# Scores and score maxima in two 64-row groups of TensorE, a key stack without zeros, and VectorE's routing and collection steps in other slots

## The chip, the core and the metric

One core of a Trainium2 chip runs the whole program in one launch. The metric is device microseconds (us) for one execution. Engines are named TensorE (PE in the rows; PEld is its weight load), VectorE (DVE), ScalarE (ACT), GpSimd (POOL) and SyncE (SP, which issues transfers here). `L218` is line 218 of the kernel before.

## The reference, cut to what matters

Input `x` is 16 x 512 x 128 in float32. Two layers follow each other, and every block is normalised in front and behind and added to `x`:

```python
x = x + ln(attn0(ln(x)))    # 16 heads of 8; k and v from a small latent through gelu; causal softmax
x = x + ln(ffn0(ln(x)))     # norm + mixing, then top-2 of 8 experts (128 -> 512 -> 128)
x = x + ln(attn1(ln(x)))    # 16 heads of 8; causal softmax with ALiBi slopes
x = x + ln(ffn1(ln(x)))     # top-2 of 14 experts (128 -> 256 -> 128), weights renormalised
```

The attention is exact: for every query the maximum over its allowed keys is taken before the exponential. A head has 8 channels only, so one matmul of scores contracts little.

## The kernel before, in words

The program runs attention 0 over all 16 batches, then the experts of layer 0, then attention 1, the experts of layer 1, and a last pass. The change lies in the two attention stages (and in what they need at the start).

**Stacks.** Queries and keys are held in bfloat16 as three parts whose products add up to float32 precision: six terms of 8 channels, plus rows for the slopes and for the negated maximum, make 64 rows for a head. Two heads (`half` 0 and 1) share the 128 partitions: `q_stack` has half 0 in rows 0 to 63 and half 1 in rows 64 to 127. `k_stack` has a plane for each half, in which the other half's 64 rows are zeros, so that a 128-row matmul against the shared queries gives one head. The zeros are set once in each layer by two memsets of VectorE (L598, L599), and SyncE's first stack load waits for them (L777).

**A batch is 16 slots.** Each engine has its own instruction queue, written out in the same order by `attention_tensor`, `attention_vector`, `attention_scalar`, `attention_gpsimd` and `attention_sync`. Iteration `n` of `sweep` treats several batches at once: scores, exponentials and weighting of batch n; maxima of batch n+1; projections of batch n+2; output and residual of n-1; norm, router logits of n-2; routing choice, ranks and row scatter of n-3; and, in layer 1, the collection of layer 0's expert outputs for batch n+3. Nothing is reordered at run time: an engine that waits holds back all that is queued behind it.

In a slot TensorE runs, in this order: `scores(slot, 0)`; a maximum group; now and then a small step; `scores(slot, 1)`; a second maximum group; `weigh` of the slot before (values, in four 32-column strips side by side); a third group (in slots 1, 5, 9, 13 ahead of `weigh`); and a small step on the bank `misc` (projections, transposes, router). One `scores` call is four matmuls, for each half a causal mask of 128 columns (L178) and the scores of up to 512 columns (L180). There are 32 such calls and 44 maximum groups in a batch. A maximum group is one mask (L213) and one to four matmuls (L218) into one of two banks of `m_ps`; VectorE reduces the bank (L493), and the group after next waits for that reduction. ScalarE takes the exponential from `s_ps` (L377).

VectorE's other steps stand after the maxima of a slot: `choose` in slot 5 (softmax sum, top two, one-hot), `split_max` in slots 7 and 15, `take_ranks` and `place` in slot 7, the residual in slot 11, `collect_sum` in slots 11 and 13 (the second with the statistics), `collect_add` in slot 15 (normalise and add). GpSimd scatters one of eight row groups in each slot from 8 on.

Of the kernel before, what the change touches and what calls it, by code (L numbers as in the profile page):

```python
# [12 lines left out]
P = 128  # L13
# [6 lines left out]
NB = 3  # L20
# [6 lines left out]
MAX_GROUPS = [(qt, h0, n) for qt, n in ((0, 4), (1, 2), (2, 1), (3, 1)) for h0 in range(0, 8, n)]  # L27
# [21 lines left out]
class Attention:  # L49
# [9 lines left out]
    def __init__(self, stack, ctx, nc, x_sb):  # L59
# [3 lines left out]
        def sem(name):  # L63
# [5 lines left out]
        self.k_stack = sb("k_stack", [P, NB, 2, PAIRS, T], BF16)  # L69
# [42 lines left out]
        (self.x_ready, self.xn_eps, self.y_eps, self.v_zeroed, self.v_set, self.rows_set, self.rows_written) = (sem(name) for name in  # L112
            "x_ready xn_eps y_eps v_zeroed v_set rows_set rows_written".split())
# [29 lines left out]
def attention_tensor(pe, nc, A, W, R, Q=None):  # L143
# [6 lines left out]
    def body(n, turn):  # L150
# [14 lines left out]
        def scores(slot, half_of_quad):  # L165
# [36 lines left out]
        def max_group(ph, g):  # L202
# [5 lines left out]
            if begun(count - 1):  # L208
# [92 lines left out]
        for slot in range(SLOTS):  # L301
# [48 lines left out]
            if slot == 11 and isinstance(n, int) and n == -2:  # L350
                pe.wait_ge(A.v_set, layer + 1)
# [125 lines left out]
def attention_vector(dve, nc, A, W, R, Q=None):  # L477
# [5 lines left out]
    def body(n, turn):  # L483
# [66 lines left out]
        for slot in range(SLOTS):  # L550
# [45 lines left out]
            if slot == 1 and isinstance(n, int) and n == -2:  # L596
# [12 lines left out]
            if slot in (11, 13) and has(n + 3) and layer == 1:  # L609
                collect_sum(dve, nc, Q, W, n + 3, parts=((slot - 11) // 2,))  # L610
# [8 lines left out]
def attention_gpsimd(pool, nc, A, W, R, Q=None):  # L619
# [4 lines left out]
    def body(n, turn):  # L624
# [34 lines left out]
        for slot in range(SLOTS):  # L659
# [5 lines left out]
            if slot == 1 and isinstance(n, int) and n == -2:  # L665

                g_.memset(A.v_aug[:, :, :, :, :], 0.0).then_inc(A.v_zeroed, 1)
                pool.wait_ge(A.v_zeroed, layer + 1)
# [26 lines left out]
            if slot >= 8 and has(n - 3):  # L695
                scatter(pool, nc, R, W, n - 3, cur, slot - 8)
# [6 lines left out]
def attention_sync(sp, nc, A, W, R, Q, X):  # L703
# [4 lines left out]
    def body(n, turn):  # L708
# [61 lines left out]
        if has(n + 2):  # L770
# [5 lines left out]
            if isinstance(n, int) and n == -2:  # L776
                sp.wait_ge(A.rows_set, layer + 1)  # L777
            for half in range(2):
                rows = slice(64 * half, 64 * half + 64)
                sp.dma_start(A.q_stack[rows, new, :, :], W.stack_dram[0, :, half]).then_inc(A.stack_loaded, 16)  # L780
                sp.dma_start(A.k_stack[rows, new, half, :, :], W.stack_dram[1, :, half]).then_inc(A.stack_loaded, 16)
# [142 lines left out]
class RouteVector:  # L924
# [48 lines left out]
    def choose(self, b):  # L973
# [10 lines left out]
        v.tensor_tensor(prob, prob, spread(R.sum[:, :], 2, [P, TT, E]), ALU.mult).then_inc(R.choice_step, 1)  # L984
        dve.wait_ge(R.choice_step, step + 3)
# [8 lines left out]
        last.then_inc(R.choice_step, 1)  # L994
        dve.wait_ge(R.choice_step, step + 5)
# [207 lines left out]
def collect_sum(dve, nc, R, W, b, buf=0, use=None, parts=(0, 1)):  # L1203
# [5 lines left out]
    if parts[0] == 0:  # L1209
        dve.wait_ge(R.got_loaded[buf], 16 * (use + 1))  # L1210
        dve.wait_ge(R.kept_loaded[buf], 16 * (use + 1))
    for j in parts:
        for t in range(TT):
            last = v.scalar_tensor_tensor(kept[:, t, :], got[:, t, j, :], R.weight[:, b * TT + t, j:j + 1],
                                          kept[:, t, :], ALU.mult, ALU.add)
        last.then_inc(R.got_step, 1)
        dve.wait_ge(R.got_step, step + 1 + j)
    if parts[-1] < TOP - 1:
        return
    if R.layer == 1:  # L1220
        v.tensor_scalar(kept[:, :, :], kept[:, :, :], 100.0, -100.0, ALU.min, ALU.max).then_inc(R.got_step, 1)
        dve.wait_ge(R.got_step, step + TOP + 1)
# [4 lines left out]
def collect_add(dve, nc, R, A, b, buf=0):  # L1227

    step = (COLLECT_STEPS + R.layer) * b + 3 + R.layer
# [3 lines left out]
    dve.wait_ge(R.got_step, step + 1)  # L1233
# [549 lines left out]
def sandwich(nc, x, consts, weights, out):  # L1783

    with ExitStack() as ctx:  # L1785
# [11 lines left out]
        def constant(name, ap, rows=None):  # L1797
# [8 lines left out]
        (W.ident, W.ident16, W.causal, W.before, W.ones16, W.ones32) = (constant(name, consts[name]) for name in  # L1806
            "ident ident16 causal before ones16 ones32".split())
# [37 lines left out]
        W.experts_full, W.experts_folded, W.experts_numbered = sem("experts_full"), sem("experts_folded"), sem("experts_numbered")  # L1845
# [193 lines left out]
```

## Time and profile before

| what | value |
|---|---|
| runs | 2636.69, 2639.1, 2645.12 us; median 2639.1 us |
| profiled execution | 2641.44 us, of it 2639.6 us from the first to the last instruction |
| granted TensorE clock, mean | 0.925 |
| busy over the span | PE 79%, PEld 51%, DVE 66%, ACT 55%, POOL 41% |
| attention 0, attention 1 (all batches) | about 100 to 956 us and 1417 to 2250 us of the span |

A window's row gives each engine's busy time in that stretch, then the granted clock, the DMA share and the rate. A timeline row gives start, duration, engine, line, operation, output and inputs, shape, how many like it in a row, and in brackets the idle time before it and what ended it. A matmul's duration holds its way through the array, so several overlap; the distance from one start to the next is what it occupies.

### The profile page before, as it was taken

Reading aid. Unit: us, or ns where it says so; the run is one execution under the profiler, and the core shown is the slowest. Engines: PE = TensorE matmul, PEld = TensorE weight load, DVE = VectorE, ACT = ScalarE, POOL = GpSimd, SP = SyncE. Lnnn points to the kernel's source line nnn. Section 1 sums busy time; section 2 is a strip of 40 time slices with the busy share of each in tenths; the row PEclk is TensorE's granted clock in tenths of the full one; section 3 lists DMA queues with packets and bytes.
Section 4 is the critical chain, followed back from the end, with each engine's and each line's share of the span. In section 5 each row is a group of like instructions: output and inputs, shape, how many; then the busy total and the mean of one; then the engine's idle time right before and its main releaser. Section 6 shows DMA issues by size and latency. Waiting matters only on the chain. (4 is left out here: it accounts for less than half of the span.)

```text
span 2639.6 us, 62820 instructions
## 1 busy us (share of the span) xinstructions
PE 2090.8 (79%) x17788; PEld 1338.7 (51%) x17788; DVE 1752.2 (66%) x5211; ACT 1459.1 (55%) x3386; POOL 1088.8 (41%) x1245
## 2 busy tenths in 40 slices
PE   2799999898999965999818998888888898269940
PEld 1355545554555535999704554544444554157730
DVE  3677777777777733555448878787877875335558
ACT  0366666665666641777503565655655556246644
POOL 1112434433444355777622123333333332456665
PEclk9899999999999975999958999999999999579975
DMA  6233223332223231222333433443333420323345
GB/s 151 58 97 81 71 71 94 88 99 72 71 83 90 53 97 43 69 68 69 72 96 92 105 91 94 108 110 96 87 91 102 113 78 23 107 74 88 87 131 174
DMA packets 212522, 233.89 MB, mean 89 GB/s; under 512 B 30572, under 2 KB 191916, under 8 KB 204012
## 3 DMA queue, kind: packets, MB, share of 16 engines
q1 hardware_dynamic: 192236, 193.55, 28.2%
q0 software_dynamic: 17792, 36.76, 4.4%
q8 instruction: 130, 2.13, 0.4%
q14 instruction: 124, 1.02, 0.1%
q10 hardware_dynamic: 2240, 0.44, 0.1%
HBM read 127.98 MB, written 103.72 MB: 88 GB/s over the span
## 5 line engine op out<-in xcount | busy, mean ns | idle before, releaser
L493 DVE TENSOR_REDUCE neg_max<-m_ps 128x1 f32<-128x384 f32 (+3 forms) x1408 | 861.5, 638 | 334.3 <-PE m_ps L218 321.4
L377 ACT ACTIVATE probs<-s_ps 128x1024 f32<-128x1024 f32 (+3 forms) x1024 | 693.3, 702 | 434.9 <-PE s_ps L180 426.8
L218 PE MATMUL m_ps<-k_stack,q_stack 128*128 128x128 bf16 (+3 forms) x2048 | 514.2, 306 | 0.0
L180 PE MATMUL s_ps<-q_stack,k_stack 128*128 128x512 bf16 (+3 forms) x2048 | 505.7, 302 | 0.0
L213 PE MATMUL m_ps<-causal_sb,ident_sb 128*128 128x128 bf16 (+2 forms) x1408 | 353.2, 251 | 165.8 <-DVE neg_max L493 104.6
L178 PE MATMUL s_ps<-ident_sb,causal_sb 128*128 128x128 bf16 x2048 | 410.4, 221 | 30.1 <-ACT probs L377 19.5
L196 PE MATMUL o_ps<-probs,v_aug 128*32 128x512 f32 (+3 forms) x4096 | 383.2, 446 | 0.5 <-issue 0.4
L1456 POOL DMA_INDIRECT token_out<-x_out,x_ids x278 | 298.4, 1074 | 154.7 <-issue 88.4
L1196 POOL DMA_INDIRECT sorted_in<-route_rows,route_row x256 | 255.9, 1000 | 195.5 <-DVE route_row L1041 112.6
L1390 ACT ACTIVATE x_hidden<-s_ps,x_tile 128x128 f32<-128x128 f32 x828 | 242.8, 366 | 123.8 <-PE s_ps L1357 85.9
L213 PEld LDWEIGHTS m_ps<-causal_sb,ident_sb 128*128 128x128 bf16 x1408 | 137.8, 98 | 313.9 <-DVE neg_max L493 239.4
L178 PEld LDWEIGHTS s_ps<-ident_sb,causal_sb 128*128 128x128 bf16 x2048 | 197.4, 99 | 116.9 <-ACT probs L377 59.5
L180 PEld LDWEIGHTS s_ps<-q_stack,k_stack 128*128 128x128 bf16 x2048 | 201.4, 98 | 94.8 <-issue 11.9
L1357 PE MATMUL s_ps<-x_rows_t,x_tile 128*128 128x128 f32 x1656 | 246.7, 286 | 2.8 <-POOL x_tile L1450 1.2
L218 PEld LDWEIGHTS m_ps<-k_stack,q_stack 128*128 128x128 bf16 x2048 | 194.2, 100 | 73.2 <-issue 6.4
L1367 PE MATMUL m_ps<-x_tile,x_hidden 128*128 128x128 f32 x1656 | 231.0, 275 | 0.2 <-DVE x_out L1432 0.2
L1357 PEld LDWEIGHTS s_ps<-x_rows_t,x_tile 128*128 128x128 f32 x1656 | 210.1, 194 | 20.1 <-issue 4.8
L1367 PEld LDWEIGHTS m_ps<-x_tile,x_hidden 128*128 128x128 f32 x1656 | 208.3, 193 | 0.4 <-issue 0.4
L1430 DVE SCALAR_TENSOR_TENSOR x_ids<-x_rows,x_tile 128x1 uint32<-128x1 f32 x278 | 77.1, 277 | 131.1 <-PE m_ps L1367 124.8
L656 POOL TENSOR_TENSOR part<-rest,part 128x512 bf16<-128x512 f32 x64 | 73.8, 1154 | 206.7 <-DVE part L582 206.7
L196 PEld LDWEIGHTS o_ps<-probs,v_aug 128*32 128x32 f32 x4096 | 81.4, 108 | 111.4 <-issue 63.6
L1422 DVE COPY x_tile<-x_weights 128x643 f32 (+1 forms) x139 | 87.7, 631 | 72.1 <-issue 71.3
(212 smaller groups left out, 2857.8 us busy)
## 6 DMA issues: line engine op xcount, KB each, us to landing
q_stack<-stack_dram SPq DMA_DIRECT2D x64, 512.0 KB
k_stack<-stack_dram SPq DMA_DIRECT2D x64, 512.0 KB
stack_dram<-part SPq DMA_DIRECT2D x64, 384.0 KB
x_rows<-sorted_in SPq DMA_DIRECT2D x278, 65.0 KB
stack_dram<-part SPq DMA_DIRECT2D x64, 256.0 KB
stack_dram<-part SPq DMA_DIRECT2D x64, 128.0 KB
route_shared<-token_out SPq DMA_DIRECT2D x16, 512.0 KB, 4.3
last_got_sb<-token_out SPq DMA_DIRECT2D x16, 512.0 KB, 4.1
```

The lines of the kernel that those rows point to most:

```text
L178: mm(bank[:, 0:P], W.causal[:, :], W.ident16[:, :], start=True, stop=False, skip_group_check=True)
L180: last = mm(bank[:, 0:T - kt * P], A.k_stack[:, cur, half, pair, kt * P:(kt + 1) * P], A.q_stack[:, cur, pair, kt * P:T], start=False, sto ...
L196: last = mm(W.o_ps[32 * c:32 * c + 32, kt * P:T], A.v_aug[:, buf, kt, 4 * j + c, :], A.probs[:, g % 4, half, 0:T - kt * P], start=(kt == 0 ...
L213: mm(bank[:, :, keys - P:keys], W.ident16[:, :], W.causal[:, :].unsqueeze(1).to_broadcast([P, heads, P]), start=True, stop=False, skip_gro ...
L218: last = mm(bank[:, h - h0, :], A.q_stack[:, nxt, pair, qt * P:(qt + 1) * P], A.k_stack[:, nxt, half, pair, 0:keys], start=False, stop=(h ...
L377: do(A.probs[:, g % 4, :, 0:T - kt * P], W.s_ps[:, 2 * (g % 2):2 * (g % 2) + 2, 0:T - kt * P], ACT.Exp, scale=SCALE).then_inc(A.probs_read ...
L493: v.tensor_reduce(A.neg_max[:, ph, qt, h0:h0 + heads], W.m_ps[:, g % 2, 0:heads * (qt + 1) * P].rearrange("p (h k) -> p h k", h=heads), AX ...
L1196: pool.indirect_dma_start(W.sorted_in, bass.IndirectOffsetOnAxis(ap=R.row[:, turn, t, j:j + 1], axis=0), R.rows[:, turn, t, :], None).then ...
L1357: last = mm(W.s_ps[:, i, f * P:(f + 1) * P], X.tile[:, (k + 1) % 8, f * P:(f + 1) * P], X.rows_t[:, i, :], start=True, stop=True)
L1367: last = mm(W.m_ps[:, i, 0:C], X.hidden[:, (k - 1) % 4, f * P:(f + 1) * P], X.tile[:, (k - 1) % 8, F + f * C:F + (f + 1) * C], start=(f == ...
L1390: last = nc.scalar.activation(X.hidden[:, (k + 1) % 4, f * P:(f + 1) * P], W.s_ps[:, i, f * P:(f + 1) * P], func, bias=X.tile[:, (k + 1) % ...
L1456: pool.indirect_dma_start(W.token_out, bass.IndirectOffsetOnAxis(ap=X.ids[:, b:b + 1], axis=0), X.out[:, b, :], None).then_inc(X.out_writt ...
```

## The change

- `k_stack` loses the planes with zeros: both halves lie in one plane, each in its own 64 rows. The memsets and the wait for them go.
- In `scores` the mask of each half becomes two matmuls of 64 rows and 64 columns, and the scores use 64 rows; the order is mask part 0 of half 0 and half 1, mask part 1 of both, scores of both. Halves sit in different row groups and write different banks.
- In `max_group` the mask becomes two matmuls of 64 columns for each head, all in the 64 rows of the group's half. `MAX_GROUPS` alternates between the halves.
- `choose` is cut into `share` (slot 2), `pick` (slot 4) and `choose` (slot 5). `place` goes from slot 7 to 9, and the scatter starts in slot 9, with two in slot 15. `collect_sum` goes to slots 8 and 12, its statistics to 13, the normalisation from 15 to 14; the addition stays in 15.
- Two masks are loaded or made at the start (four small comparisons and one product on VectorE).

```diff
-        self.k_stack = sb("k_stack", [P, NB, 2, PAIRS, T], BF16)
+        self.k_stack = sb("k_stack", [P, NB, PAIRS, T], BF16)
...
+MAX_GROUPS = [(qt, h0 + 4 * half, n) for qt, n in ((0, 4), (1, 2), (2, 1), (3, 1)) for h0 in range(0, 4, n)
+              for half in range(2)]
...
+            banks = [W.s_ps[:, 2 * (g % 2) + half, :] for half in range(2)]
+            for part in range(2):
+                for half in range(2):
+                    rows = slice(64 * half, 64 * half + 64)
+                    mm(banks[half][:, 64 * part:64 * part + 64], W.later_keys[rows, part, :], W.ident16[rows, rows],
+                       start=part == 0, stop=False, skip_group_check=True)
             for half in range(2):
-                bank = W.s_ps[:, 2 * (g % 2) + half, :]
-                mm(bank[:, 0:P], W.causal[:, :], W.ident16[:, :], start=True, stop=False,
-                   skip_group_check=True)
-                last = mm(bank[:, 0:T - kt * P],
-                          A.k_stack[:, cur, half, pair, kt * P:(kt + 1) * P],
-                          A.q_stack[:, cur, pair, kt * P:T], start=False, stop=True, skip_group_check=True)
+                rows = slice(64 * half, 64 * half + 64)
+                last = mm(banks[half][:, 0:T - kt * P],
+                          A.k_stack[rows, cur, pair, kt * P:(kt + 1) * P],
+                          A.q_stack[rows, cur, pair, kt * P:T], start=False, stop=True, skip_group_check=True)
...
-            mm(bank[:, :, keys - P:keys], W.ident16[:, :],
-               W.causal[:, :].unsqueeze(1).to_broadcast([P, heads, P]), start=True, stop=False,
-               skip_group_check=True)
+            rows = slice(64 * (h0 // 4), 64 * (h0 // 4) + 64)
+            for part in range(2):
+                at = keys - P + 64 * part
+                mm(bank[:, :, at:at + 64], W.earlier_queries[rows, part, :],
+                   W.ident16[rows, rows].unsqueeze(1).to_broadcast([64, heads, 64]), start=part == 0, stop=False,
+                   skip_group_check=True)
             for h in range(h0, h0 + heads):
-                half, pair = h // 4, 4 * ph + h % 4
-                last = mm(bank[:, h - h0, :], A.q_stack[:, nxt, pair, qt * P:(qt + 1) * P],
-                          A.k_stack[:, nxt, half, pair, 0:keys], start=False,
+                pair = 4 * ph + h % 4
+                last = mm(bank[:, h - h0, :], A.q_stack[rows, nxt, pair, qt * P:(qt + 1) * P],
+                          A.k_stack[rows, nxt, pair, 0:keys], start=False,
                           stop=(h == h0 + heads - 1), skip_group_check=True)
...
-                v.memset(A.k_stack[64:P, :, 0, :, :].bitcast(F32), 0.0)
-                v.memset(A.k_stack[0:64, :, 1, :, :].bitcast(F32), 0.0).then_inc(A.rows_set, 1)
+            if slot == 2 and has(n - 3):
+                route.share(n - 3)
+            if slot == 4 and has(n - 3):
+                route.pick(n - 3)
             if slot == 5 and has(n - 3):
                 route.choose(n - 3)
-            if slot == 7 and has(n - 3):
+            if slot == 9 and has(n - 3):
                 route.place(n - 3, cur)
...
-            if slot in (11, 13) and has(n + 3) and layer == 1:
-                collect_sum(dve, nc, Q, W, n + 3, parts=((slot - 11) // 2,))
+            if slot in (8, 12) and has(n + 3) and layer == 1:
+                collect_sum(dve, nc, Q, W, n + 3, j=(slot - 8) // 4)
+            if slot == 13 and has(n + 3) and layer == 1:
+                collect_stats(dve, nc, Q, n + 3)
+            if slot == 14 and has(n + 3) and layer == 1:
+                collect_normalise(dve, nc, Q, n + 3)
...
-            if slot >= 8 and has(n - 3):
-                scatter(pool, nc, R, W, n - 3, cur, slot - 8)
+            if slot >= 9 and has(n - 3):
+                scatter(pool, nc, R, W, n - 3, cur, slot - 9)
+            if slot == SLOTS - 1 and has(n - 3):
+                scatter(pool, nc, R, W, n - 3, cur, TOP * TT - 1)
```

## Rows read from the trace of the kernel before

**Rows 1.** Windows: the two attention stages; columns as named above

```profile
100.50:956.00 855.50, 778.42 (x6930) 432.92 (x6928) 608.76 (x1686) 541.98 (x1103) 310.94 (x386) 0.99 0.29 77
1417.00:2250.00 833.00, 735.44 (x6720) 415.60 (x6718) 641.97 (x1808) 500.10 (x1064) 254.17 (x300) 0.98 0.34 90
```

**Rows 2.** Windows: one batch of each stage, first score matmul to the next batch's

```profile
536.81:591.89 55.08, 50.47 (x453) 28.30 (x450) 41.34 (x118) 35.26 (x73) 22.75 (x28) 1.00 0.31 84
2005.97:2060.47 54.50, 46.87 (x437) 26.73 (x434) 43.98 (x128) 32.19 (x70) 18.77 (x23) 1.00 0.38 100
```

**Rows 3.** Waits of the whole span: total, times, longest

```profile
ACT probs L377 <- PE s_ps L180: 426.8, 311, 7.6
DVE neg_max L493 <- PE m_ps L218: 321.4, 457, 18.6
```

**Rows 4.** Timeline of TensorE, attention 0, slots 11 and 12

```profile
523.86 0.33 PE L218 MATMUL m_ps<-k_stack,q_stack 128*128 128x384 bf16 x1
524.12 1.16 PE L277 MATMUL misc<-wku_sb,gelu 64*128 64x128 f32 x8
525.21 0.23 PE L178 MATMUL s_ps<-ident_sb,causal_sb 128*128 128x128 bf16 x1
525.27 0.38 PE L180 MATMUL s_ps<-q_stack,k_stack 128*128 128x512 bf16 x1
...
525.76 0.22 PE L213 MATMUL m_ps<-causal_sb,ident_sb 128*128 128x128 bf16 x1
525.82 0.33 PE L218 MATMUL m_ps<-k_stack,q_stack 128*128 128x384 bf16 x1
525.98 0.22 PE L178 MATMUL s_ps<-ident_sb,causal_sb 128*128 128x128 bf16 x1
```

**Rows 5.** Timeline of TensorE, attention 0, slot 7: five small rank matmuls

```profile
564.31 0.19 PE L1144 MATMUL misc<-route_chosen,before_sb 128*128 128x32 bf16 x1
...
564.45 0.22 PE L178 MATMUL s_ps<-ident_sb,causal_sb 128*128 128x128 bf16 x1
```

**Rows 6.** Timeline of TensorE, attention 0: where it waits in one batch

```profile
542.78 0.28 PE L213 MATMUL m_ps<-causal_sb,ident_sb 128*128 128x256 bf16 x1 [1.09 <-DVE neg_max L493]
...
555.72 0.44 PE L287 MATMUL misc<-ident_sb,heads_out 128*128 128x128 f32 x2 [1.09 <-ACT full L408]
...
566.61 0.49 PE L1111 MATMUL misc<-mix_sb,route_turned 128*128 128x128 f32 x2 [1.02 <-DVE route_rank L1023]
...
575.23 0.23 PE L178 MATMUL s_ps<-ident_sb,causal_sb 128*128 128x128 bf16 x1 [0.44 <-ACT probs L377]
```

**Rows 7.** Windows of 2 us, attention 0: the end of the stack loads

```profile
590.00:592.00 2.00, 2.00 (x26) 1.20 (x25) 1.53 (x4) 0.77 (x2) 0.00 (x0) 1.00 0.04 12
```

**Rows 8.** Timeline of TensorE, attention 1: where it waits in one batch

```profile
2010.07 0.28 PE L213 MATMUL m_ps<-causal_sb,ident_sb 128*128 128x256 bf16 x1 [1.60 <-DVE neg_max L493]
...
2038.02 0.28 PE L213 MATMUL m_ps<-causal_sb,ident_sb 128*128 128x256 bf16 x1 [2.69 <-DVE neg_max L493]
...
2050.61 0.23 PE L213 MATMUL m_ps<-causal_sb,ident_sb 128*128 128x128 bf16 x1 [0.66 <-DVE neg_max L493]
```

**Rows 9.** Timeline of VectorE in the same batch: steps that the change moves

```profile
2007.11 1.11 DVE L919 TENSOR_SCALAR route_shared<-route_shared,route_got_mean_var,route_got_rstd 128x128 f32<-128x128 f32 x4
2008.72 0.69 DVE L1235 TENSOR_TENSOR x_sb<-x_sb,route_shared 128x512 f32 x1 [0.50 <-DVE route_shared L919]
...
2035.71 0.27 DVE L1032 TENSOR_TENSOR route_hot_rank<-route_hot,route_rank 128x112 f32<-128x112 f32 x1
...
2037.07 0.17 DVE L1044 TENSOR_TENSOR route_seen<-route_seen,route_new 128x14 bf16<-128x14 bf16 x1
...
2048.75 1.13 DVE L1214 SCALAR_TENSOR_TENSOR route_shared<-route_shared,weight 128x128 f32<-128x128 f32 x4
```

**Rows 10.** Timeline of VectorE at the start of attention 1

```profile
1352.98 5.18 DVE L599 MEMSET k_stack<- 64x6144 f32 x1 [1.32 <-issue]
1358.09 0.35 DVE L582 CAST part<-rest 128x512 bf16<-128x512 f32 x1
```

More of the change, by code:

```diff
@@ L780, in body @@
                 sp.dma_start(A.q_stack[rows, new, :, :], W.stack_dram[0, :, half]).then_inc(A.stack_loaded, 16)
-                sp.dma_start(A.k_stack[rows, new, half, :, :], W.stack_dram[1, :, half]).then_inc(A.stack_loaded, 16)
+                sp.dma_start(A.k_stack[rows, new, :, :], W.stack_dram[1, :, half]).then_inc(A.stack_loaded, 16)
     spare = W.sorted_in[R.n * REGION:R.n * REGION + R.n * P, :].rearrange("(e p) c -> p e c", p=P)
@@ L971, in logits, with share @@
                                 ALU.add).then_inc(R.less_ready, 1)
-    def choose(self, b):
+    def share(self, b):
         dve, nc, R = self.dve, self.nc, self.R
@@ L984, in choose, with pick @@
         v.tensor_tensor(prob, prob, spread(R.sum[:, :], 2, [P, TT, E]), ALU.mult).then_inc(R.choice_step, 1)
+    def pick(self, b):
+        dve, nc, R = self.dve, self.nc, self.R
+        v, E = nc.vector, R.n
+        step = self.CHOICE_STEPS[R.layer] * b + 1
         dve.wait_ge(R.choice_step, step + 3)
@@ L994, in choose @@
         last.then_inc(R.choice_step, 1)
+    def choose(self, b):
+        dve, nc, R = self.dve, self.nc, self.R
+        v, E = nc.vector, R.n
+        step = self.CHOICE_STEPS[R.layer] * b + 1
         dve.wait_ge(R.choice_step, step + 5)
@@ L1200, with collect_sum @@
 COLLECT_STEPS = 4
-def collect_sum(dve, nc, R, W, b, buf=0, use=None, parts=(0, 1)):
+def collect_sum(dve, nc, R, W, b, j, buf=0, use=None):
     v = nc.vector
@@ L1208, in collect_sum, with collect_stats @@
     use = b if use is None else use
-    if parts[0] == 0:
+    if j == 0:
         dve.wait_ge(R.got_loaded[buf], 16 * (use + 1))
         dve.wait_ge(R.kept_loaded[buf], 16 * (use + 1))
[L1212 to L1219, printed above, removed]
+    else:
+        dve.wait_ge(R.got_step, step + j)
+    for t in range(TT):
+        last = v.scalar_tensor_tensor(kept[:, t, :], got[:, t, j, :], R.weight[:, b * TT + t, j:j + 1],
+                                      kept[:, t, :], ALU.mult, ALU.add)
+    last.then_inc(R.got_step, 1)
+def collect_stats(dve, nc, R, b, buf=0):
+    kept = R.kept[buf]
+    step = (COLLECT_STEPS + R.layer) * b
+    dve.wait_ge(R.got_step, step + TOP)
     if R.layer == 1:
-        v.tensor_scalar(kept[:, :, :], kept[:, :, :], 100.0, -100.0, ALU.min, ALU.max).then_inc(R.got_step, 1)
+        nc.vector.tensor_scalar(kept[:, :, :], kept[:, :, :], 100.0, -100.0, ALU.min, ALU.max).then_inc(R.got_step, 1)
         dve.wait_ge(R.got_step, step + TOP + 1)
@@ L1224, in collect_sum, with collect_normalise @@
                    step + TOP + 1 + R.layer, R.got_var)
-def collect_add(dve, nc, R, A, b, buf=0):
-    step = (COLLECT_STEPS + R.layer) * b + 3 + R.layer
+def collect_normalise(dve, nc, R, b, buf=0):
     kept = lambda t: R.kept[buf][:, t, :]
@@ L1232, in collect_add @@
     tiles_normalise(nc, kept, kept, R.got_mean_var, R.got_rstd).then_inc(R.got_step, 1)
-    dve.wait_ge(R.got_step, step + 1)
+def collect_add(dve, nc, R, A, b, buf=0):
+    dve.wait_ge(R.got_step, (COLLECT_STEPS + R.layer) * (b + 1))
     rows = A.x[:, bass.ds(b * TT, TT), :]
@@ L1904, in _ @@
             pe.wait_ge(W.folded, 1)
+            pe.wait_ge(masks_made, 1)
             for layer in range(2):
@@ L1929, in _ @@
             dve.wait_ge(W.folded, 1)
+            for half in range(2):
+                rows = slice(64 * half, 64 * half + 64)
+                for part in range(2):
+                    mark = nc.vector.tensor_scalar(W.earlier_marks[rows, part, :], W.numbers[rows, 0:P], W.partition[rows, 0:1],
+                                                   float(64 * (part - half)), ALU.subtract, ALU.is_lt)
+            mark.then_inc(marks_made, 1)
+            dve.wait_ge(marks_made, 1)
+            nc.vector.tensor_scalar(W.earlier_queries[:, :, :], W.earlier_marks[:, :, :], NEG, None,
+                                    ALU.mult).then_inc(masks_made, 1)
             R[1].kept = bufs["kept"]
```

24 lines of the change are left out of this document (13 added, 11 removed).

## The prediction

> **What bounds the kernel now.** I read the windows first. The two attention stages take 855.5 and 833.0 of the 2639.6 us [rows 1], 64% of the span, and only they change, beside the start of each. TensorE is busy 91% and 88% of them, VectorE 71% and 77%. Those are averages over sixteen batches with a lead-in and a tail, so I go on to one batch. A batch lasts 55.08 us in layer 0 and 54.50 us in layer 1; TensorE is busy for 50.47 and 46.87 us of them, VectorE for 41.34 and 43.98 us, ScalarE for 35.26 and 32.19 us [rows 2]. No engine fills the batch. The waits show why: ScalarE waits 426.8 us in all for scores and VectorE 321.4 us for a bank of maxima [rows 3], so the readers of PSUM are often early. Yet the timeline shows TensorE waiting at the same few places of every batch, 1.09, 1.09, 1.02 and 0.44 us in the batch of layer 0 [rows 6] and 1.60, 2.69 and 0.66 us in that of layer 1 [rows 8]. The kernel is bound by a chain that changes hands: in most slots by what TensorE issues, in a few by a step of VectorE or ScalarE. A shorter TensorE is worth something only in the former; a moved VectorE step only in the latter.
>
> **The pair of scores.** One call of `scores` at 512 columns now occupies 0.55 us, from 525.21 to 525.76 [rows 4]: 0.06 for a mask, the columns of the scores, and that again. At 2.4 GHz, the granted clock being 1.00 in the batch [rows 2], the columns and masks of the shorter calls make 0.44, 0.33 and 0.22 us. Halves in separate rows may run side by side. No row shows 64-row matmuls of bf16 in two groups, so the price has bounds. Lower: they don't overlap, columns are the same, gain 0. Nearest row for a small matmul: five with stationaries of their own leave within 0.14 us, 25 to 28 ns each [rows 5]. So four masks cost 0.10, the two scores their columns once (0.213 us for 512) and one more start of 0.025: 0.34, 0.29, 0.23, 0.18 us. That saves 0.21, 0.15, 0.09, 0.04; with eight calls of each length, 3.9 us a batch if all counted. Upper: masks too run side by side, 0.06 for four, and the second score starts at once: 0.19 saved on average, 6.0 us a batch. I take the middle price, which comes from the nearest row.
>
> The Trainium skill ("TensorE: Matmul & The Clock Gate", section "Measured speedup vs the span model") puts about 4 ns between the starts of matmuls in different tiles of the array. By that figure the upper end would hold, and the sum below would be some 22 us lower; no 64-row pair in this trace shows it.
>
> **Switches.** Where TensorE passes from 128 rows to 64 and back, the trace has a price: ahead of the 64-row projection a matmul of 384 columns occupies 0.26 us (523.86 to 524.12), ahead of a 128-row one 0.16 us (525.82 to 525.98) [rows 4]. So a switch costs 0.10 us. Small steps with 128 rows now stand between 64-row scores, maxima and values: I count 18 new switches a batch in layer 0 and 20 in layer 1, at most 1.8 and 2.0 us. The lower bound is 0, if the row's 0.10 belongs to the float32 step and not to the rows; I take 0.10.
>
> **Maxima.** Each of 44 groups gets one matmul more with half the columns: same columns, same time. Alternating halves let two groups in a row overlap in slots 1, 5, 9 and 13 where the bank is free: a few tenths.
>
> **Sum for a batch of layer 0.** VectorE keeps nearly the same work here, and stretches that another engine ends keep their length: up to slot 1 (means and reductions, wait 1.09), slots 3 to 5 (ScalarE, 1.09), up to slot 8 (ranks, 1.02), slots 9 and 10 (ScalarE, 0.44) [rows 6], and the logits in slot 14. By where these waits lie, 14 of 32 calls are on the path: 4, 2, 3 and 5 of the four lengths, -0.84 - 0.30 - 0.27 - 0.20 = -1.6. Nine switches lie there, +0.9; overlapped maxima -0.27; `place` no longer ahead of a maximum -0.2. Together -1.2 us.
>
> **Sum for a batch of layer 1.** Here VectorE's steps decide. Slot 0: the normalisation takes 1.11 us, the addition follows 0.50 later [rows 9], and TensorE's 1.60 us wait [rows 8] follows these; with the normalisation in slot 14, -1.45. Slots 1 to 5: calls less switches, -0.5. Slots 6 and 7: `choose` in three parts delays no maximum as long, -0.7. Slot 8: TensorE waits 2.69 us [rows 8] behind `place`, about 1.5 us from 2035.71 to 2037.24 [rows 9], and what precedes it; -2.2. Slots 8 and 9 now hold one `collect_sum`, 1.13 us [rows 9], and `place`: +0.4, because TensorE arrives earlier too. Slots 10 to 12: the wait of 0.66 behind the old sum goes, -0.7. Slots 13 to 15: statistics and normalisation, 1.1 us, land here: +0.8. Together -4.35.
>
> **Starts.** In layer 1 the two memsets of 5.18 us [rows 10] hold the cast behind them until 1358.09; without them the first stack goes some 6 us earlier. In layer 0 they lie in a longer lead-in: I take -2, and +1 for making the masks, which TensorE's first attention step waits for. If the loads of the first batch hid them, nothing comes of it; that is 7 us.
>
> **What stays covered.** The stack loads carry the same bytes (the zeros were never loaded); their share has fallen to 0.04 two microseconds ahead of the next batch's first maximum [rows 7], and the slots behind their start shrink by less than 1.4 us. If that cover went, they would be late next. GpSimd's first scatter now waits for `place` two slots later; behind it in GpSimd's queue stand the deviation for the statistics and the output rows, some 3 us later, with consumers in slots 11 and 12, some 5 us behind. In slot 14 VectorE waits for GpSimd's deviation; behind that stand the reductions of slot 15, for which TensorE would wait. I cost both at 0.
>
> **Total.** Layer 1: 13 full batches by -4.3 is -56, the other three -2 each. Layer 0: 14 by -1.2 is -17, the two last, emptier ones -2.5 each. Starts -7. Together -91. The profiled execution took 2641.4 us and the median of the runs is 2639.1, 2.3 less; so 2550, or 2548 on the median's scale. With the upper price of a pair, -112: 2527. I predict 2540, between them. With the price of switches at 0 and at twice 0.10, the likeliest case spans 2500 to 2585.
>
> **Rivals.**
> A, TensorE sets the whole batch: all 32 calls count, 4 us in both layers (-128), and half of the waits of layer 1 go too (-2.4 by 16, -38): 2473. For it: its busy time of 50.5 and 46.9 us [rows 2]. Against: the waits of layer 0 [rows 6] stay. 0.15.
> B, the readers of PSUM are the bound: VectorE, busy 44 of 54.5 us, takes up what TensorE gives, and only the moved steps and the starts count, -3 by 15 and -7: 2588. For it: waits on the reductions [rows 8]. Against: VectorE itself waits 321.4 us for maxima [rows 3]. 0.15. In "TensorEngine Tiling (Array Packing)", section "PSUM Bottleneck", the Trainium skill says that tiling speeds TensorE but not the emptying of PSUM, which would give this case.
> C, the row groups don't run side by side (a change that doesn't do what it says): calls gain nothing, switches stay. Layer 0 +0.7 by 14, layer 1 -3 by 13, starts -7: 2603. 0.12.
> D, on the other side: loads of weights are not hidden any more. A call has six instead of four and a maximum group one more. A load is busy 432.92 us / 6928 = 62 ns on average [rows 1]. If all were exposed, a call would take 6 by 0.062 + 0.13 = 0.51 us against 0.385, +0.12 a call, and a group 0.06 more; with 14 calls and 22 groups on the path in layer 0, all of them and -3 for the moves in layer 1, 16 x 3.0 + 16 x 3.5 - 7 = +97: about 2736. It decides from about 45 ns a load. Against it: five matmuls with their loads in 0.14 us [rows 5]. 0.06.
> The forecast has 0.52.
>
> **Chances and range.** What a measurement can tell from no change is about 0.3%, 8 us. Faster come the forecast, A, B and C but for a share of the last, 0.88; within 8 us 0.05; slower D and the tail of C, 0.07. The range 2465 to 2615 takes in A, B and C and leaves out D and the tails.
>
> **What would show it.** In the profile after: the pair at 512 columns from 0.55 to 0.34 us; two scores starting about 0.03 apart; 0.10 more ahead of a 128-row small step; the waits of 1.60 and 2.69 us gone, new ones in slots 9 and 14; layer 0's batch near 54 us, layer 1's near 50. The prediction is wrong if halves start one after the other's columns, if switches cost several tenths, or if layer 0 gains several us, which would mean that its waits were consequences of a late TensorE.

## The result and the profile after

The changed kernel takes 2634.35 us (median of 12 runs, 2629.78 to 2640.95), the kernel before 2642.66 us in the same rounds. The ratio is 0.9969, 95% interval 0.9958 to 0.998: some 8 us faster, where 2540 us and a range of 2465 to 2615 were forecast. The profiled execution has a span of 2636.6 us.

The first line to read is that of the core: its span and the mean clock that TensorE was granted, 0.925 before.

```profile
core 0: 2636.6 us, clock 0.878
```

The windows of the two attention stages and of one batch of each layer, with the columns of [rows 1] and [rows 2]:

```profile
107.50:982.00 874.50, 726.13 (x8623) 376.30 (x8623) 610.69 (x1688) 540.35 (x1104) 308.94 (x385) 0.92 0.29 75
1446.00:2247.50 801.50, 670.66 (x8409) 346.59 (x8407) 645.02 (x1808) 494.44 (x1064) 256.49 (x301) 0.92 0.35 94
...
783.95:838.95 55.00, 45.92 (x561) 24.16 (x557) 41.25 (x118) 34.98 (x73) 22.65 (x28) 0.94 0.33 85
2019.60:2070.60 51.00, 42.81 (x549) 22.35 (x541) 44.03 (x128) 31.80 (x71) 18.57 (x22) 0.93 0.39 107
```

Attention 0 became longer, 874.5 for 855.5 us, attention 1 shorter, 801.5 for 833.0, and both start later after what precedes them. The granted clock, 0.99 and 0.98 in [rows 1], is 0.92 in both. There are only two levels, 2.4 and 1.2 GHz, so 0.92 means that for 16% of these stages TensorE ran at 1.2 GHz. TensorE's busy time fell by 52 and 65 us all the same: the work did shrink, and the batch of layer 0 did not follow.

The totals of the waits, to be held against [rows 3]; the last row is 104.6 us in 143 waits before:

```profile
ACT probs L384 <- PE s_ps L184: 424.9, 306, 7.7
...
DVE neg_max L500 <- PE m_ps L225: 296.9, 301, 18.7
...
PE m_ps L220 <- DVE neg_max L500: 167.2, 204, 2.4
```

ScalarE waits as long as before. What changed sides is the bank of maxima: VectorE waits less for TensorE, and TensorE waits 63 us more for VectorE.

**One call of scores.** TensorE's timeline in attention 0, the start of slot 0 (four masks, two scores of 512 columns, the next step), as in [rows 4]:

```profile
783.95 0.23 PE L180 MATMUL s_ps<-ident_sb,later_keys_sb 64*128 64x64 bf16 x4
784.02 0.38 PE L184 MATMUL s_ps<-q_stack,k_stack 64*128 64x512 bf16 x2
784.24 0.38 PE L220 MATMUL m_ps<-ident_sb,earlier_queries_sb 64*128 64x256 bf16 x2
```

Four masks of 64 columns take 0.07 us, where 256 columns one after the other make 0.11 at 2.4 GHz, and two scores of 512 columns take 0.22 us, where the columns of one make 0.21. The call costs 0.29 us for 0.55 before. The halves do run side by side, masks too.

**Where TensorE waits in that batch**, to be held against [rows 6]:

```profile
786.45 0.28 PE L220 MATMUL m_ps<-ident_sb,earlier_queries_sb 64*128 64x128 bf16 x2 [0.64 <-DVE neg_max L500]
789.99 0.39 PE L220 MATMUL m_ps<-ident_sb,earlier_queries_sb 64*128 64x128 bf16 x2 [1.76 <-DVE neg_max L500]
...
804.83 0.66 PE L294 MATMUL misc<-ident_sb,heads_out 128*128 128x128 f32 x4 [1.31 <-ACT full L415]
...
815.07 1.16 PE L1134 MATMUL misc<-mix_sb,route_turned 128*128 128x128 f32 x8 [1.35 <-DVE route_rank L1046]
...
823.19 0.23 PE L180 MATMUL s_ps<-ident_sb,later_keys_sb 64*128 64x64 bf16 x4 [0.62 <-ACT probs L384]
```

All the waits of [rows 6] are there and each is longer, 1.76 for 1.09 at the head of the batch, and one of 0.64 has come in front. VectorE's timeline over the same stretch says why:

```profile
785.70 1.98 DVE L500 TENSOR_REDUCE neg_max<-m_ps 128x4 f32<-128x512 f32 x3 [0.17 <-DVE max_part L517]
787.60 0.86 DVE L534 BATCH_NORM_STATS2 stats<-x_sb 128x6 f32 x4
788.61 0.38 DVE L539 BATCH_NORM_AGGREGATE mean_var<-stats 128x2 f32<-128x6 f32 x4 [0.15 <-DVE stats L534]
...
789.25 1.29 DVE L500 TENSOR_REDUCE neg_max<-m_ps 128x2 f32<-128x512 f32 x2
```

VectorE works without a gap worth the name (0.17 us at most). TensorE, which reaches this place earlier, waits 2.40 us in the two rows for 1.09 before.

**What the clock does then.** Windows of 2 us in attention 1, in the first slots of the batch that starts at 2019.8:

```profile
2020.00:2022.00 2.00, 1.27 (x23) 0.93 (x18) 1.91 (x6) 1.02 (x1) 0.50 (x1) 1.00 0.11 35
2022.00:2024.00 2.00, 0.79 (x16) 0.42 (x13) 1.93 (x5) 0.56 (x3) 0.00 (x0) 1.00 0.01 4
2024.00:2026.00 2.00, 1.41 (x18) 0.60 (x15) 1.57 (x3) 2.00 (x8) 0.63 (x2) 0.75 0.66 175
2026.00:2028.00 2.00, 1.95 (x18) 0.80 (x22) 0.81 (x3) 2.00 (x4) 0.60 (x1) 0.50 0.67 223
2028.00:2030.00 2.00, 2.00 (x12) 0.71 (x4) 0.62 (x2) 0.33 (x1) 0.00 (x0) 0.50 0.09 22
```

TensorE waits for VectorE (busy for 2.06 of the first 4 us), the clock goes to 0.50, and the heavy slots 1 and 2 run at 1.2 GHz with TensorE fully busy, while VectorE is now the one that waits (0.62 of 2 us busy). Slot 1 of this layer (from its first mask to that of slot 2) takes 5.6 us in such batches, and 3.6 in the few in which the clock stayed up. In attention 0 the full batches with 3 to 7 us at the low clock last 53.6 to 55.3 us, away from the loop's return (taken up at the end), and those with 10 us and more 56.7 to 59.8.

### The profile page after: what moved, and what is told of

Read it like the earlier page. It is cut to its first block and busy times, and to the rows that moved or that the text cites. A ratio compares the mean times of both kernels' runs of the same rounds, so it can differ in the third digit from the quotient of the medians.

```text
span 2636.6 us, 69735 instructions
## 1 busy us (share of the span) xinstructions
PE 1983.6 (75%) x21244; PEld 1216.2 (46%) x21244; DVE 1741.0 (66%) x5212; ACT 1452.3 (55%) x3386; POOL 1087.6 (41%) x1245
## 5 line engine op out<-in xcount | busy, mean ns | idle before, releaser
L220 PE MATMUL m_ps<-ident_sb,earlier_queries_sb 64*128 64x64 bf16 (+2 forms) x2816 | 347.9, 215 | 228.9 <-DVE neg_max L500 167.2
L225 PE MATMUL m_ps<-k_stack,q_stack 64*128 64x128 bf16 (+3 forms) x2048 | 485.6, 327 | 0.0
L200 PE MATMUL o_ps<-probs,v_aug 128*32 128x512 f32 (+3 forms) x4096 | 426.9, 491 | 0.6
L220 PEld LDWEIGHTS m_ps<-ident_sb,earlier_queries_sb 64*128 64x128 bf16 x2816 | 215.8, 99 | 442.2 <-DVE neg_max L500 327.1
L184 PE MATMUL s_ps<-q_stack,k_stack 64*128 64x512 bf16 (+3 forms) x2048 | 398.4, 314 | 2.4 <-issue 2.4
L180 PE MATMUL s_ps<-ident_sb,later_keys_sb 64*128 64x64 bf16 x4096 | 326.5, 199 | 54.5 <-ACT probs L384 32.8
L180 PEld LDWEIGHTS s_ps<-ident_sb,later_keys_sb 64*128 64x128 bf16 x4096 | 194.8, 96 | 217.7 <-issue 117.7
L225 PEld LDWEIGHTS m_ps<-k_stack,q_stack 64*128 64x128 bf16 x2048 | 186.6, 103 | 6.1
L184 PEld LDWEIGHTS s_ps<-q_stack,k_stack 64*128 64x128 bf16 x2048 | 144.8, 98 | 3.4 <-issue 3.4
L1430 ACT ACTIVATE x_tile<-x_weights 128x643 f32 (+1 forms) x139 | 104.0, 748 | 56.6 <-DVE x_weights L1794 25.3
```

Of the source, the lines that this page charges most:

```text
L180: mm(banks[half][:, 64 * part:64 * part + 64], W.later_keys[rows, part, :], W.ident16[rows, rows], start=part == 0, stop=False, skip_group ...
L184: last = mm(banks[half][:, 0:T - kt * P], A.k_stack[rows, cur, pair, kt * P:(kt + 1) * P], A.q_stack[rows, cur, pair, kt * P:T], start=Fal ...
L200: last = mm(W.o_ps[32 * c:32 * c + 32, kt * P:T], A.v_aug[:, buf, kt, 4 * j + c, :], A.probs[:, g % 4, half, 0:T - kt * P], start=(kt == 0 ...
L220: mm(bank[:, :, at:at + 64], W.earlier_queries[rows, part, :], W.ident16[rows, rows].unsqueeze(1).to_broadcast([64, heads, 64]), start=par ...
L225: last = mm(bank[:, h - h0, :], A.q_stack[rows, nxt, pair, qt * P:(qt + 1) * P], A.k_stack[rows, nxt, pair, 0:keys], start=False, stop=(h ...
```

## The experiments

Theory 1: the row groups bring the granted clock down, and that costs about what they save. Two texts below split it by the cause: 1a, because TensorE has less to do and waits; 1b, because half of the rows stand idle in a matmul of 64 rows. Theory 2: the other engines bind, and the clock is a side effect. The ratios are to the kernel before, timed in the same rounds; the windows are 600 us inside attention 0 and 550 us inside attention 1 for each. First those of the changed kernel:

```profile
300.00:900.00 600.00, 495.27 (x5873) 259.74 (x5875) 432.65 (x1217) 368.50 (x770) 238.14 (x294) 0.92 0.32 84
1550.00:2100.00 550.00, 457.98 (x5664) 237.87 (x5662) 457.12 (x1301) 335.95 (x736) 188.27 (x221) 0.91 0.37 101
```

**The moves alone.** TensorE, the stack with its zeros and the order of the maxima are put back:

```diff
-                    mm(banks[half][:, 64 * part:64 * part + 64], W.later_keys[rows, part, :], W.ident16[rows, rows], ...
+                mm(bank[:, 0:P], W.causal[:, :], W.ident16[:, :], start=True, stop=False, ...
...
+                v.memset(A.k_stack[64:P, :, 0, :, :].bitcast(F32), 0.0)
```

> TensorE, the key stack with its zeros and the maxima's order as before; only VectorE's and GpSimd's steps in their new slots. Theory 1 (the 64-row matmuls let the granted clock fall, and that takes back what they and the moves save): the mean granted clock stays at 0.92 or more, layer 1's batch falls by 2 to 3 us from 54.5, layer 0's stays at 55, the time is 2590 to 2610. Theory 2 (the moves themselves bring nothing, because their new slots wait as long as the old ones did): 2630 to 2645 at the old clock.

```profile
300.00:900.00 600.00, 549.93 (x4916) 310.37 (x4919) 448.53 (x1270) 383.23 (x797) 241.65 (x300) 0.99 0.32 82
1550.00:2100.00 550.00, 497.25 (x4586) 284.00 (x4584) 464.93 (x1340) 339.43 (x742) 192.99 (x226) 0.99 0.38 103
```

2603.66 us, ratio 0.9861 (0.9844 to 0.9877), inside what theory 1 gave. The clock stays at 0.99; a batch lasts 54.4 us in layer 0 and 51.2 in layer 1, where it fell by 3.3, a little more than expected. So the moves are worth 36 us by themselves, and the row groups take 28 of them back (0.9969 less 0.9861).

**The row groups alone**, with VectorE's and GpSimd's steps in their old slots:

```diff
-            if slot == 9 and has(n - 3):
+            if slot == 7 and has(n - 3):
                 route.place(n - 3, cur)
...
```

> The row groups and the new stack, VectorE's and GpSimd's steps in their old slots. Theory 1 (clock): the mean granted clock is 0.89 or less, layer 0's batches differ by whether the clock falls in them, and the time is 2640 to 2690, no better than before. Theory 2 (the row groups gain, the moves lose): below 2620.

```profile
300.00:900.00 600.00, 500.65 (x5779) 265.84 (x5780) 425.18 (x1212) 364.62 (x763) 238.05 (x294) 0.89 0.31 82
1550.00:2100.00 550.00, 446.66 (x5103) 232.50 (x5104) 408.75 (x1169) 305.18 (x668) 165.59 (x197) 0.85 0.34 91
```

2708.94 us, ratio 1.0258 (1.0229 to 1.0287): 70 us slower than before, worse than theory 1's upper end. Behind VectorE's long old steps TensorE waits up to 3.5 us at a time (2.4 in the changed kernel), and in layer 1 the clock is lowest, 0.85. The two parts of the change do not add up: 36 us faster and 70 us slower by themselves, 8 us faster together.

**Masks over 128 rows**, in an otherwise changed kernel:

```diff
-            for part in range(2):
-                for half in range(2):
-                    mm(banks[half][:, 64 * part:64 * part + 64], W.later_keys[rows, part, :], W.ident16[rows, rows], ...
+            for half in range(2):
+                mm(banks[half][:, 0:P], W.causal[:, :], W.ident16[:, :], start=True, stop=False, ...
```

> The changed kernel with each mask written as before by one matmul of 128 rows; scores and maxima keep 64 rows and the side-by-side order, so a batch has 108 matmuls fewer. Theory 1 (clock): more of the array works in the light slots, the low-clock time in the attention stages (263 us) falls by a third or more, and the time is 2590 to 2630. Theory 2 (only TensorE's length counts, side-by-side masks save 0.04 us a call): 1 to 2 us more a batch, 2650 to 2680. Theory 3 (the longer instruction stream stalls TensorE where the loop goes back): the idle stretch at the loop's return is 2.5 to 3 us again instead of 4.6 to 6.2, which alone is worth about 11 us.

2881.26 us, ratio 1.0931 (1.0911 to 1.095). The times of both theories missed by 200 us or more. (The third, on the loop's return, is taken up below.) The timeline of attention 0 names the price that all had left out; the row under it is the window in attention 0:

```profile
600.54 0.27 PE L178 MATMUL s_ps<-ident_sb,causal_sb 128*128 128x128 bf16 x2
600.75 0.28 PE L182 MATMUL s_ps<-q_stack,k_stack 64*128 64x256 bf16 x2
600.96 0.23 PE L216 MATMUL m_ps<-causal_sb,ident_sb 128*128 128x128 bf16 x1
...
300.00:900.00 600.00, 587.31 (x4235) 266.86 (x4234) 394.13 (x1108) 340.81 (x694) 211.46 (x262) 0.93 0.27 72
```

Two masks of 128 columns occupy 0.21 us, where 256 columns at 2.4 GHz make 0.11: the passage to 64 rows costs 0.10. Two scores side by side, 256 columns each, occupy 0.21 for 0.11: the passage back costs 0.10 again. A batch has 76 such calls and groups, 152 passages: an estimate of 15 us of TensorE in each batch. That is the prediction's price of a switch, bound to the rows now and not to float32. In attention 0 TensorE was busy 587 of 600 us here (a passage counts as busy) and the clock still was 0.93, so low stretches don't need a long wait ahead of them.

**Added matmuls ahead of TensorE's waits.** They have weights of zero and are added onto the value bank, which they leave as it is:

```diff
+            if slot % TT == 1:
+                pe.wait_ge(A.quad_ready, TT * now + slot // TT)
+            for i in range(FILL[slot, place]):
+                mm(W.o_ps[:, :], W.zeros[0:128, :].bitcast(BF16)[:, 0:P], A.q_stack[0:128, cur, 0, :],
+                   start=slot % TT == 1, stop=False, skip_group_check=True)
```

> The changed kernel with 16 matmuls more a batch, 128 rows by 512 columns with weights of zero, added onto the value bank (the sums stay as they are) in slots 0, 1, 12, 13 and 14, ahead of places where TensorE waits 0.6 to 1.8 us. Theory 1 (clock): the granted clock stays high in slots 0 to 3, slot 1 takes 4.7 instead of 6.45 us in layer 0 and 3.6 instead of 5.6 in layer 1, and the time falls to 2560 to 2610 although TensorE has 3.4 us more to do in each batch. Theory 2 (the waits are what they are and the clock does not matter): 2640 to 2690.

```profile
300.00:900.00 600.00, 524.60 (x6178) 267.41 (x6178) 443.27 (x1254) 377.76 (x791) 242.95 (x301) 0.97 0.32 84
1550.00:2100.00 550.00, 474.04 (x5842) 242.23 (x5840) 460.53 (x1311) 334.17 (x732) 191.92 (x224) 0.98 0.38 103
```

2621.93 us, ratio 0.9927 (0.9909 to 0.9946). Slot 1 of layer 0 does fall from 6.45 to 4.80 us in most batches and the clock rises to 0.97 and 0.98, but in layer 1 the matmuls of slots 1 and 12 lay on the path (slot 1 still 5.4 us); the time lies between the two expectations. More work on TensorE made the kernel faster.

**The same on 64 rows** (the slices above end at 64):

> The filled kernel with its 16 added matmuls on 64 rows instead of 128, the same length. Theory 1a (idle time): the same clock and time as the filled kernel, 2615 to 2630. Theory 1b (rows): more low stretches, 2630 to 2645.

```profile
300.00:900.00 600.00, 522.73 (x6153) 268.93 (x6149) 439.40 (x1238) 376.14 (x787) 243.25 (x301) 0.95 0.32 84
1550.00:2100.00 550.00, 471.67 (x5872) 244.83 (x5864) 462.94 (x1316) 337.23 (x742) 187.40 (x221) 0.96 0.37 102
```

2625.85 us, ratio 0.9933 (0.9912 to 0.9955). TensorE is as busy as with 128 rows, the clock is lower in both layers, 0.95 and 0.96 for 0.97 and 0.98, and over the whole program it is 0.897 to 0.904 in the six runs of this kernel and 0.908 to 0.912 in the four of the other. That speaks for the rows. The time lies in the range that 1a gave, and the times of the two kernels are not told apart.

**Placed for each layer:**

```diff
+L0 = {(0,2):3, (1,2):4, (4,2):2, (5,0):2, (12,2):3, (13,2):2, (14,4):3}   # (slot, place): how many
+L1 = {(0,1):2, (0,2):4, (13,2):3, (14,4):3}
```

> The changed kernel with added matmuls placed for each layer: in layer 1 none in slots 1 and 12, where they lay on the path, and six in slot 0; in layer 0 four more in slots 4 and 5. Theory 1 (clock): layer 1's slot 1 falls from 5.36 to about 3.7 us, its batch to 49 to 50, layer 0's batch to 53.5 to 54, the time is 2575 to 2605. Theory 2 (VectorE and ScalarE bind, the clock is a side effect): 2615 to 2635.

2601.68 us, ratio 0.9844 (0.9821 to 0.9867). Layer 1's slot 1 takes 3.53 us in every batch, as theory 1 had it, the batch 49.0 to 52.1 us away from the loop's return; layer 0's is mostly 53.6 to 56.0, not as low as forecast. The added work, which can only cost TensorE time, goes with 33 us less (0.9969 less 0.9844) and with a clock of 0.97 in both windows. So the low clock costs at least those 33 us, more than the 28 that the row groups took back.

**No masks at all**, on 128 rows, with the moves:

```diff
-                mm(bank[:, 0:P], W.causal[:, :], W.ident16[:, :], start=True, stop=False, ...
...
-            mm(bank[:, :, keys - P:keys], W.ident16[:, :], W.causal[:, :].unsqueeze(1).to_broadcast([P, heads, P]), ...
```

> Leaves out the causal masks (the 64 + 44 mask matmuls of a batch), everything else as in the run with the moves alone: 128 rows, stack with zeros. So TensorE is shortened by about 6 us a batch with no matmul of 64 rows. Theory 1a (the clock falls because TensorE has less to do and waits): low stretches appear in slots 0 to 2 and 13 to 15 as in the changed kernel, and the time is 2590 to 2620, hardly less than 2604. Theory 1b (the clock falls because half of the array's rows are idle in 64-row matmuls): the clock stays at 1.00 in the batches and the time is 2560 to 2590.

```profile
300.00:900.00 600.00, 494.62 (x3857) 243.83 (x3902) 456.32 (x1316) 394.31 (x832) 250.21 (x310) 0.99 0.31 81
1550.00:2100.00 550.00, 451.42 (x3591) 224.79 (x3637) 479.07 (x1392) 350.13 (x776) 202.60 (x237) 0.98 0.38 105
```

2527.92 us, ratio 0.9561 (0.9545 to 0.9577), far below both expectations. This is the run that decides. TensorE is busy for 494.62 and 451.42 us here and for 495.27 and 457.98 us in the changed kernel: nearly the same idle time. Over the whole span TensorE's waits for a reduction are as many and as long, too (167.2 us in 204 waits in the row of the changed kernel above):

```profile
PE m_ps L213 <- DVE neg_max L488: 160.8, 205, 2.5
```

The clock is 0.99 and 0.98 here, 0.92 and 0.91 there. Equal busy time could mislead, since at half the clock the same work keeps TensorE busy for longer. So here are stretches that begin at the full clock, first of the changed kernel, then of the one without masks:

```profile
2010.00:2012.00 2.00, 1.69 (x23) 1.00 (x22) 1.92 (x7) 2.00 (x5) 1.47 (x2) 1.00 0.99 205
2012.00:2014.00 2.00, 1.36 (x11) 0.30 (x11) 2.00 (x5) 1.36 (x2) 0.55 (x1) 1.00 0.97 238
2014.00:2016.00 2.00, 2.00 (x28) 1.81 (x25) 0.97 (x8) 0.30 (x1) 0.60 (x2) 0.69 1.02 213
...
1998.00:2000.00 2.00, 0.75 (x14) 0.59 (x7) 1.93 (x7) 1.38 (x2) 0.00 (x0) 1.00 0.72 241
2000.00:2002.00 2.00, 1.77 (x15) 1.19 (x13) 2.00 (x4) 1.28 (x3) 1.05 (x1) 1.00 0.03 10
2002.00:2004.00 2.00, 0.52 (x6) 0.27 (x10) 2.00 (x6) 1.87 (x10) 0.15 (x1) 1.00 0.44 146
```

In the changed kernel TensorE was busy for 3.05 of 4 us and the clock fell; without masks it was busy for 3.04 of 6 us, and the clock stayed at 1.00, until 2012 us at least. With 128 rows TensorE waited that much and kept its clock; with 64 it did not. And a shorter TensorE is worth 76 us against the moves alone, so theory 2 does not hold as it stood.

**Row groups in layer 1 only**, on the stack with zeros, with the added matmuls there:

```diff
+            if layer == 1:
+                ...
+                          A.k_stack[rows, cur, half, pair, kt * P:(kt + 1) * P],
```

> Row groups in layer 1 only, with the added matmuls of the previous kernel there; layer 0 computes scores and maxima over 128 rows with the stack that has zeros; VectorE's steps in the new slots in both. Theory 1 (in layer 1 the row groups gain 2 us a batch at a high clock, in layer 0 next to nothing): layer 0 as with the moves alone, 54.4 a batch, layer 1 at 49 to 50, the time is 2570 to 2595, less than the 2603.7 of the moves alone. Theory 2: the same or more than 2604.

2610 us, ratio 0.9878 (0.9861 to 0.9894): missed. The clock in layer 1 is 0.95 and a batch mostly 49.0 to 51.4 us, hardly below the 51.2 of the moves alone, and 54.3 to 55.0 around each return of the loop. The 2 us that I had read off one late batch are not to be had throughout.

**The placing back in slot 7:**

```diff
-            if slot == 9 and has(n - 3):
+            if slot == 7 and has(n - 3):
                 route.place(n - 3, cur)
```

> The kernel with the moves alone, but the placing back in slot 7 and the scatter from slot 8, as before. If the prediction's term for this move is right (slot 8 loses 2.2 us, slot 9 gains some), layer 1's batch rises by 1.4 to 1.8 us from 51.2, layer 0's by 0.2 to 0.7, and the time is 2622 to 2640. If VectorE's load in slots 8 and 9 as a whole sets the time, the place in it makes no difference: 2600 to 2610.

2621.56 us, ratio 0.9922 (0.9906 to 0.9939), by the ratios 16 us more than with it in slot 9. TensorE's two waits in slots 8 and 9 of attention 1 are

```profile
2080.89 0.28 PE L213 MATMUL m_ps<-causal_sb,ident_sb 128*128 128x256 bf16 x1 [1.61 <-DVE neg_max L493]
2085.13 0.28 PE L213 MATMUL m_ps<-causal_sb,ident_sb 128*128 128x256 bf16 x1 [1.32 <-DVE neg_max L493]
```

and with the placing in slot 9 (the kernel with the moves alone) only one is left:

```profile
2015.31 0.28 PE L213 MATMUL m_ps<-causal_sb,ident_sb 128*128 128x256 bf16 x1 [1.25 <-DVE neg_max L493]
```

Layer 1's batch is 53.2 us with it in slot 7 and 51.2 in slot 9, and the difference lies in slot 8 (5.3 to 5.8 us for 3.8 in most batches). That is more than the 1.4 to 1.8 us expected here, and near the 2.2 that the prediction gave to slot 8.

**Maxima over whole blocks in layer 0**, with the moves:

```diff
+            if layer == 1:
                 mm(bank[:, :, keys - P:keys], W.ident16[:, :], W.causal[:, :].unsqueeze(1).to_broadcast([P, heads, P]), ...
```

> The kernel with the moves alone, but layer 0 takes its maxima over whole blocks of keys, without the masks (44 matmuls of a batch left out; the masks in the scores stay, so the softmax is over the same keys, only shifted by another maximum). Everything stays at 128 rows. Theory 1b (128-row work can be shortened and the clock stays): layer 0's batch falls by 1 to 1.5 us from 54.4, about half of what the run without any masks gained there, the granted clock stays at 1.00 in it, and the time is 2580 to 2592. If VectorE's chain of reductions alone sets layer 0: 2600 to 2606.

```profile
300.00:900.00 600.00, 530.12 (x4575) 282.31 (x4572) 451.88 (x1292) 391.49 (x823) 249.03 (x307) 0.99 0.31 82
1550.00:2100.00 550.00, 499.66 (x4635) 285.74 (x4635) 468.76 (x1356) 343.58 (x750) 201.26 (x235) 1.00 0.38 103
```

2581.01 us, ratio 0.9769 (0.9753 to 0.9785). Layer 0's batch falls from 54.4 to 52.5 us, more than expected, and the clock stays at 0.99. VectorE's reductions are the same, so they alone do not set layer 0.

**The first sum in slot 10** instead of 8, in the kernel just described. It tells whether that sum, 1.13 us in [rows 9] and 2.04 us with the moves (below), was slowed by GpSimd:

```diff
-            if slot in (8, 12) and has(n + 3) and layer == 1:
-                collect_sum(dve, nc, Q, W, n + 3, j=(slot - 8) // 4)
+            if slot in (10, 12) and has(n + 3) and layer == 1:
+                collect_sum(dve, nc, Q, W, n + 3, j=(slot - 10) // 2)
```

> The previous kernel (moves, maxima over whole blocks in layer 0) with the first sum of the collected rows in slot 10 instead of 8, where GpSimd has no operation with two large inputs. If the 2.04 us of that sum came from meeting GpSimd's 1.2 us operation, it takes 1.13 us again, slots 8 and 9 together lose about a microsecond in layer 1 and slot 10 gains at most that much: 2566 to 2581. If the sum is slow for another reason it stays at 2.0 us, and the time is 2581 or more.

```profile
1991.36 1.14 DVE L1238 SCALAR_TENSOR_TENSOR route_shared<-route_shared,weight 128x128 f32<-128x128 f32 x4
1997.21 1.13 DVE L1238 SCALAR_TENSOR_TENSOR route_shared<-route_shared,weight 128x128 f32<-128x128 f32 x4
```

2574.82 us, ratio 0.9746 (0.9731 to 0.9761). Both sums take 1.13 us again. Slot 9 loses 1.2 us and slot 11 gains 0.9, so a batch wins 0.3 us, and the intervals of the two kernels overlap: most of it comes back as a later wait. It is the fastest version here that computes the reference (layer 0's softmax is shifted by a maximum over more keys than the allowed ones), 66 us below the kernel before and, by the ratios, 59 below the changed one, with none of the row groups in it.

## Why the prediction was wrong, by its own steps

**The step that failed** is the one that took the clock over: the calls were priced "At 2.4 GHz, the granted clock being 1.00 in the batch", and nothing was put down for the case that the changed kernel would not keep it. It kept 0.92 in both stages. That the low clock comes with the 64 rows is shown by two comparisons at equal busy time (no masks against the change; added matmuls of 128 against 64 rows), its price of at least 33 us by the added matmuls. An upper bound is an estimate from the windows: at 0.92 the two stages spend about 268 us at the low clock, for about 50 before, and the same work at the full clock would take at most half of the difference less, some 110 us. The forecast was some 90 us off, so the clock can be the whole of it or a third; the terms below share the rest, and these runs do not divide it further. What exactly the chip counts is not settled either. The Trainium skill ("TensorE: Matmul & The Clock Gate", section "HAM oscillation — how this bites in real kernels") ties the loss of clock to gaps in which TensorE waits. The rows of the changed kernel from 2020 us on agree, with TensorE busy for 2.06 of 4 us ahead of the fall, but the run without masks was busy for 3.04 of 6 us at a clock that stayed at 1.00, so in this kernel such waiting does not suffice by itself.

**The pair of scores** was taken at 0.34 us and is 0.29: the upper price was the true one. The Trainium skill's few nanoseconds between tiles ("TensorE: Matmul & The Clock Gate", "Measured speedup vs the span model") agree with two 512-column scores in 0.22 us. Rival C is out.

**Switches** at 0.10 us are right, and the lower bound, that they belong to float32, is out.

**Layer 0** was to gain 1.2 us a batch. Where the clock mostly stays up it lasts 53.2 to 53.7 us in the changed kernel and its filled versions, against 54.4 with the moves alone and 55.1 in [rows 2], about that gain; with the clock as it is the stage is 19 us longer. The counting of calls held only in part: in the changed kernel, against the moves alone and at the full clock in both, the light slots 7 and 11 are shorter by 0.4 and 1.1 us and the slots after them, 8 and 12, longer by 0.4 and 0.8, because TensorE waits there for VectorE (1.35 us for 0.81 in slot 8, 0.88 for none in slot 12). That is rival B, at those places. Rival A is out: the waits of [rows 6] all stayed.

**Layer 1** was to gain 4.3 us and gains 3.5, of it 3.3 by the moves alone. Of their terms the placing is right, and so are the two of -0.7 (slots 6 and 7, slots 10 to 12). The normalisation is mis-sized: slot 0 went from 4.84 to 4.37 us in the kernel with the moves alone, -0.5 for -1.45. Against it, slots 13 and 14, put at +0.8 with slot 15, changed by +0.5 and -0.5: the two errors nearly cancel, which is luck. Slot 9 pays 1.2 for 0.4, and the sum moved in front of it takes 2.03 us, not the 1.13 of [rows 9]. VectorE's timeline, then GpSimd's, in the changed kernel:

```profile
2050.74 2.03 DVE L1238 SCALAR_TENSOR_TENSOR route_shared<-route_shared,weight 128x128 f32<-128x128 f32 x4
```

```profile
2050.91 1.19 POOL L667 TENSOR_TENSOR part<-rest,part 128x512 bf16<-128x512 f32 x1 [2.91 <-DVE part L589]
```

In its new slot it meets an operation of GpSimd and is 0.9 us longer in every batch; in slot 10 it is not. I had priced a moved step by its old neighbours.

**Starts** were to give 7 us. Attention 0's first exponential comes 6.7 us later than before (TensorE's first step there starts 2.8 us later, where 1 had been put for making the masks), and the stretch from the last exponential of attention 0 to the first of attention 1 is 4 us longer. The memsets are gone (the cast behind them starts 12.6 us after GpSimd's own memset, 18.8 us with them), but the kernel with the moves alone, which has the memsets, shows the same 4 us, and the one with the row groups alone, which has neither memsets nor moves, is 1 us shorter than before. So the lengthening came with the moves, and the memsets were worth about 1 us at most. What in the moves does it is not shown; one thing more that stands against a gain is in the windows, where TensorE runs at 0.53 of its clock from 1447 to 1459 us, in the first batch, and had 0.85 in the 34 us ahead of the first batch before.

**Covers costed at nothing.** The loads of the stacks are now late in some batches: TensorE waits for `k_stack` 13 times for 9, and slot 0 is 5.4 to 6.5 us in those of layer 0 (3.3 in others), in part at the low clock. At the loop's return TensorE stands still for

```profile
666.16 0.23 PE L180 MATMUL s_ps<-ident_sb,later_keys_sb 64*128 64x64 bf16 x4 [4.56 <-issue]
...
1968.03 0.29 PE L180 MATMUL s_ps<-ident_sb,later_keys_sb 64*128 64x64 bf16 x4 [6.11 <-issue]
```

where the row at 649.64 us of the kernel before has 2.49, and the clock falls behind it. The forecast did not have this. The length of TensorE's stream does not explain it: the kernel with whole masks has the short stream and 1.84 us in layer 0, but the kernel with the moves has the old stream and 3.87 us in layer 1, and the filled one, with the longest, about 3 us there. What causes it stays open.

Rival D (weight loads) is out: the masks with a stationary each leave every 0.02 us.

## What to carry to other kernels

Splitting TensorE's rows shortened it here, but the matmuls of 64 rows cost the clock: read the granted clock of the profile after before the busy shares, and price the same sum at half the clock for the stretches behind TensorE's waits. Keep neighbours at one row count, since each change of it costs 0.10 us here. A step moved in time is priced by its new neighbours, also on the engines beside it.

## What the hardware showed that was not expected

At equal busy time (495 of 600 us) the clock was 0.99 with matmuls of 128 rows and 0.92 where scores and maxima had 64. Matmuls that add zeros made the program 33 us faster. Four multiply-adds of VectorE took 2.03 us for 1.13 while GpSimd ran one 1.19 us operation of two inputs; the Trainium skill ("SBUF — State Buffer", section "SBUF: two separate sides") describes one port pair for both engines that is held for a whole instruction, and the 0.9 us agree with it.
